# A nested-width attention layer rebuilt as a stream, with three ring banks and one result bank in every stream

## The edit

- The nested layer becomes a `Stream` of 64 steps (four batches of 16, two heads of 32 by 128 queries each, `rows=32`, no bias tiles). Scores contract over 32 rows, q isn't padded any more. Both normalizations of all 16 tiles are worked out once, ahead of the stream; the projections of the next batch and of the last one are jobs. The value bias is added where a result bank is copied out.
- Every stream has three ring banks in place of two and one result bank in place of two. ScalarE copies the result bank at the head of its step, ahead of its two copies and two exponentials; before, that came behind them.
- The fill of the DRAM tensor `sent` with zeros (9984 KB) is issued in the first attention layer, behind its weights, and no longer in the setup layer.
- Semaphores are cleared by four engines, a quarter each.
- In the deformable layer VectorE's share of the jobs comes one unit later, and GpSimd does `portion` ahead of `differences`.

```diff
@@ setup_layer, sync @@
             sp.wait_ge(x_in, 16)
-            sp.wait_ge(blank_ready, 1)
-            sp.dma_start(core.sent.rearrange("(j p) d -> p j d", p=P), ...).then_inc(core.cleared, 16)
@@ Stream.__init__ @@
-        self.ring = [s.ps(f"ring{i}", [P, 512]) for i in range(2)]
-        self.out = [s.ps(f"out_ps{c}", [P, S]) for c in range(2)]
+        self.rows, self.turns = rows, QT * 64 // rows
+        self.ring = [s.ps(f"ring{i}", [P, 512]) for i in range(3)]
+        self.out = s.ps("out_ps", [P, S])
+        self.scores_used = self.maxed if biased else self.exped
@@ Stream.open @@
-        if r >= 2:
-            who, count = self.uses[r - 2]
+        if r >= 3:
+            who, count = self.uses[r - 3]
@@ Stream.tensor, values @@
-                if n >= 2 * QT and n % QT == 0:
-                    pe.wait_ge(self.out_kept, n // QT - 1)
+                if n >= self.turns and n % self.turns == 0:
+                    pe.wait_ge(self.out_kept, n // self.turns)
+            q, at = n * QT // self.turns % QT, n % (self.turns // QT) * 2 * self.rows
             for t in range(NT // 2) if part == 0 else range(NT // 2, NT):
                 for j in range(2):
-                    last = nc.tensor.matmul(self.out[n // QT % 2][64 * j:64 * j + 64, n % QT * P:(n % QT + 1) * P], v(n, j, t),
+                    r = at + j * self.rows
+                    last = nc.tensor.matmul(self.out[r:r + self.rows, q * P:(q + 1) * P], v(n, j, t),
@@ Stream.scalar @@
         for n in range(self.first, self.end):
+            done = n - self.VALUES_LAG - 1
+            if self.alive(done) and done % self.turns == self.turns - 1:
+                act.wait_ge(self.valued, done + 1)
+                keep(done // self.turns, self.out).then_inc(self.out_kept, 1)
             for what, j in ("c0", "c1", "e0", "e1") if self.copies_first else ("c0", "e0", "c1", "e1"):
...
-            done = n - self.VALUES_LAG - 1
-            if self.alive(done) and done % QT == QT - 1:
-                act.wait_ge(self.valued, done + 1)
-                keep(done // QT, self.out[done // QT % 2]).then_inc(self.out_kept, 1)
@@ Stream.vector, maximum @@
+                if not self.biased:
+                    if u >= 8:
+                        dve.wait_ge(self.exped, u - 7)
+                    nc.vector.tensor_reduce(self.neg[:, u % 8:u % 8 + 1], self.scores[n % self.pairs * 2 + j][:], AX, ALU.max,
+                                            negate=True).then_inc(self.maxed, 1)
+                    continue
@@ thin_heads_layer, sync @@
             sp.dma_start(wv_sb[:], chunked(wv)).then_inc(w_in, 16)
+            if not full:
+                sp.wait_ge(w_in, 48)
+                sp.dma_start(core.sent.rearrange("(j p) d -> p j d", p=P), ...).then_inc(core.cleared, 16)
@@ nested_layer @@
+    SPAN, OS = DC * QT * 2, 3
+    steps = B * SPAN
+    def jobs(n):
+        b, at = n // SPAN + 1, n % SPAN
+        todo = []
+        if 0 <= b < B:
+            todo += [("x", b, c) for c in range(DC) if at == 5 + c]
+            todo += [("k", b, c) for c in range(DC) if at == 7 + c]
+            todo += [("q", b, c) for c in range(DC) if at == 9 + c]
+            todo += [("v", b, h) for h in range(2) if at == 11 + h]
+        if 2 <= b <= B + 1:
+            todo += [("proj", b - 2, e) for e in range(QT) if at == 4 + 3 * e]
+        return todo
...
-        att = TurnedAttention(s, DH, S)
+        st = Stream(s, S, steps, 5 - SPAN, SPAN, lambda n: S, jobs, probs=8, biased=0, rows=DH)
...
-            with pe.Fori(0, B) as b:
...
+            def rows(n, j):
+                return slice(DH * (n % 2 * 2 + j), DH * (n % 2 * 2 + j + 1))
+            st.tensor(nc, pe, core,
+                      lambda n, j: qT[n // SPAN % 2][rows(n, j), n // (2 * QT) % DC, n // 2 % QT * P:(n // 2 % QT + 1) * P],
+                      lambda n, j: kT[n // SPAN % 2][rows(n, j), n // (2 * QT) % DC, :],
+                      lambda n, j, t: v[n // SPAN % 2][:, t, ...], ready, values_ready, job)
...
-                    for h in range(HG):
-                        own = slice(h * DH, (h + 1) * DH)
-                        last = nc.scalar.activation(q_own[own, h, m, :], pj[m % 2][own, :], ACT.Identity,
-                                                    bias=cols[own, 0, m:m + 1], scale=QS)
+                return nc.scalar.activation(outT[c % OS][:], out[:], ACT.Identity, bias=cols[:, 2, c % DC:c % DC + 1])
...
@@ clear_semaphores @@
-            for made in Scope.used:
+            for made in Scope.used[0::4]:
                 pool.sem_clear(made)
...
+            for made in Scope.used[1::4]:
+                dve.sem_clear(made)
...
@@ deformable_layer @@
-                if u % UB == 4 and u // UB + 1 < B:
-                    differences(u // UB + 1)
                 if u >= 5 and (u - 5) % NK == NK - 1:
                     portion((u - 5) // NK)
+                if u % UB == 5 and u // UB + 1 < B:
+                    differences(u // UB + 1)
...
-                for key in settled(u, U + 6):
+                for key in settled(u, U + 6, 2):
```

More of the change, by code:

```diff
@@ L335, with __init__ @@
     HEADS, TURN_LAG, VALUES_LAG = 2, 2, 3
-    def __init__(self, s, nk, steps, first, tail, keys, jobs, probs=6, turned=4, biased=4, by_vector=("proj",), lead=0, copies_first=False):
+    def __init__(self, s, nk, steps, first, tail, keys, jobs, probs=6, turned=4, biased=4, by_vector=("proj",), lead=0, copies_first=False, rows=64):
         self.nk, self.steps, self.first, self.end = nk, steps, first, steps + tail
         self.keys, self.jobs, self.lead, self.copies_first = keys, jobs, lead, copies_first
-        self.deep, self.width = nk // 512, min(nk, 512)
-        self.pairs = 2 // self.deep
+        self.pairs = 2 // (nk // 512)
+        self.rows, self.turns = rows, QT * 64 // rows
+        self.scored, self.maxed, self.exped, self.divided = s.sem("scored"), s.sem("maxed"), s.sem("exped"), s.sem("divided")
         self.scores = [s.ps(f"scores{i}", [P, nk]) for i in range(2 * self.pairs)]
-        self.ring = [s.ps(f"ring{i}", [P, 512]) for i in range(2)]
-        self.out = [s.ps(f"out_ps{c}", [P, S]) for c in range(2)]
+        self.ring = [s.ps(f"ring{i}", [P, 512]) for i in range(3)]
+        self.out = s.ps("out_ps", [P, S])
         self.probs = [s.sb(f"probs{i}", [P, nk]) for i in range(probs)]
@@ L374, in bank @@
     def bank(self, key):
-        return self.ring[self.use[key] % 2]
+        return self.ring[self.use[key] % 3]
     def open(self, pe, key):
         r = self.use[key]
-        if r >= 2:
-            who, count = self.uses[r - 2]
+        if r >= 3:
+            who, count = self.uses[r - 3]
             pe.wait_ge(self.kept if who == "kept" else self.taken, count)
-        return self.ring[r % 2]
+        return self.ring[r % 3]
     def tensor(self, nc, pe, core, q, k, v, ready, values_ready, job):
@@ L649, in _ @@
             sp.dma_start(wv_sb[:], chunked(wv)).then_inc(w_in, 16)
+            if not full:
+                sp.wait_ge(w_in, 48)
+                sp.dma_start(core.sent.rearrange("(j p) d -> p j d", p=P),
+                             core.blank[:].unsqueeze(1).broadcast_to([P, core.sent.shape[0] // P, D])).then_inc(core.cleared, 16)
             if full:
@@ L2160, in jobs, with settled @@
             return found
-        def settled(u, end):
-            return jobs(u) if u < 0 else jobs(u - 1) if 1 <= u <= U else ends if u == end else []
+        def settled(u, end, lag=1):
+            return jobs(u) if u < 0 else jobs(u - lag) if lag <= u < U + lag else ends if u == end else []
         ends = [("turn", B - 1, 0), ("turn", B - 1, 1)] + [("proj", B - 1, q) for q in range(QT)]
@@ L2629, in widths @@
         return [(c, min(P, m - c * P)) for c in range((m + P - 1) // P)]
+    def jobs(n):
[9 more added lines that the diff above has]
+        return todo
     with ExitStack() as ctx:
         s = Scope(nc, ctx, "l3n")
-        outer, inner = Norm(s, "outer"), Norm(s, "inner")
-        att = TurnedAttention(s, DH, S)
+        st = Stream(s, S, steps, 5 - SPAN, SPAN, lambda n: S, jobs, probs=8, biased=0, rows=DH)
         w = s.sb("w", [P, 4, DC, D])
[L2636 to L2643, removed]
+        cols, bo, ones = s.sb("cols", [P, 5, DC]), s.sb("bo", [1, D]), s.sb("ones", [1, P])
+        xn, xnT = s.sb("xn", [P, QT, D]), s.sb("xnT", [P, DC, S])
+        qT, kT, v = [[s.sb(f"{n}{i}", shape) for i in range(2)] for n, shape in (("q", [P, DC, S]), ("k", [P, DC, S]), ("v", [P, QT, D]))]
+        outT = [s.sb(f"outT{i}", [P, S]) for i in range(OS)]
+        stats, mv = s.sb("stats", [P, T, 6]), s.sb("mv", [P, T, 2])
+        std, rstd, again = s.sb("std", [P, T]), s.sb("rstd", [P, T]), s.sb("again", [P, T])
+        scale, shift = s.sb("scale", [P, T]), s.sb("shift", [P, T])
+        w_in, cols_ready, spread_ready, std_ready, xn_ready = s.sem("w_in"), s.sem("cols"), s.sem("spread"), s.sem("std"), s.sem("xn")
         NW = 16 * 10
@@ L2648, in _, with job @@
```

(171 more changed lines are left out.)

18 lines of the change are left out of this document (7 added, 11 removed).

## The program it belongs to

```python
def _layernorm(x, w, b): ...          # eps 1e-5, inside the layer; x arrives already normalized once
for e in range(4):
    xe = x[:, e * 128:(e + 1) * 128, :]
    xn = _layernorm(xe, norm_w, norm_b)
    m = 256 // 2 ** e
    xm = xn[..., :m]
    qs.append(xm @ q_w[:, :m].T + q_b)   # k, v likewise
q, k, v = (concatenate(...).reshape(b, 512, 8, 32).transpose(0, 2, 1, 3))
attn = softmax(einsum('bhqd,bhkd->bhqk', q, k) * 256 ** -0.5)
attn_out = einsum('bhqk,bhkd->bhqd', attn, v)
for e in range(4):
    xm = attn_out[:, e * 128:(e + 1) * 128, :m]
    outs.append(pad(xm @ o_w[:m, :m].T + o_b[:m]) + x_block)
```

## Baseline

| | |
|---|---|
| median of 3 runs | 4729.25 us (4722.85 to 4731.79) |
| the profiled execution | 4720.98 us, span 4719.1 us |
| TensorE (PE) busy | 3659.5 us, 78% |
| VectorE (DVE) busy | 2633.7 us, 56% |
| ScalarE (ACT) busy | 2131.2 us, 45% |
| GpSimd (POOL) busy | 657.0 us, 14% |
| nested layer with the store | 4291 to 4719 us of the span |

### Its profile

One profiled execution on the slowest core, in us unless ns is written; L12 is line 12 of the kernel. 1 busy time (PEld: TensorE's weight loads), 2 busy tenths in 40 slices (PEclk: granted clock), 3 DMA queues, 4 the chain that ended last, 5 costly groups with the idle time before them and its releaser, 6 DMA issues. The chain is left out here.

```text
span 4719.1 us, 60282 instructions
## 1 busy us (share of the span) xinstructions
PE 3659.5 (78%) x21518; PEld 2005.2 (42%) x21518; DVE 2633.7 (56%) x5720; ACT 2131.2 (45%) x3846; POOL 657.0 (14%) x431
## 2 busy tenths in 40 slices
PE   5996899958998945661899986688468777776887
PEld 2443334324554534551455555588422222113444
DVE  3661577758777742224566565100269787884554
ACT  3553344525555501110566664122137676664554
POOL 0000100000000005223000000311315444440000
PEclk8997999969999957995999998699779888887887
DMA  4000100010000003662000000377434333340000
GB/s 134 1 1 7 34 1 1 1 37 1 1 1 1 1 7 135 219 215 90 6 6 1 2 1 1 142 274 275 163 99 157 122 137 123 135 141 17 0 0 18
DMA packets 149970, 319.48 MB, mean 68 GB/s; under 512 B 19031, under 2 KB 74120, under 8 KB 144712
## 3 DMA queue, kind: packets, MB, share of 16 engines
q1 hardware_dynamic: 125176, 172.09, 11.0%
q0 software_dynamic: 24528, 143.91, 8.5%
HBM read 277.14 MB, written 38.80 MB: 67 GB/s over the span
## 5 line engine op out<-in xcount | busy, mean ns | idle before, releaser
L2327 PE MATMUL l3x_rb<-l3x_tents,l3x_kv 128*32 128x512 f32 x2560 | 355.7, 658 | 189.7 <-ACT l3x_tents L2419 187.8
L2419 ACT ACTIVATE l3x_tents<-l3x_tents 128x2048 f32<-128x2048 f32 x240 | 454.9, 1916 | 4.6 <-DVE l3x_tents L2493 4.6
L2493 DVE TENSOR_SCALAR l3x_tents<-l3x_ixb,l3x_loc 128x2048 f32<-128x2048 f32 x320 | 418.8, 1356 | 34.7 <-DMA l3x_under<-spots 34.6
L2237 POOL TENSOR_SCALAR l3x_under<-l3x_under,l3x_bounds 128x512 f32<-128x512 f32 x80 | 293.9, 3675 | 354.3 <-DMA l3x_under<-spots 354.3
L482 DVE CUSTOM_DVE_ANT_0 l2x_biased<-l2x_scores,l2x_added 128x1024 f32<-128x1024 f32 x128 | 151.5, 1221 | 217.8 <-PE l2x_scores L394 217.6
L840 ACT ACTIVATE lb_probs<-lb_tb,lb_mcol 128x512 f32<-128x512 f32 x256 | 174.9, 687 | 196.3 <-DVE lb_tb L910 107.7
L894 DVE CUSTOM_DVE_ANT_0 lb_vb<-lb_vb,lb_added 128x512 f32<-128x512 f32 x256 | 176.1, 695 | 100.7 <-PE lb_vb L723 99.1
L2327 PEld LDWEIGHTS l3x_rb<-l3x_tents,l3x_kv 128*32 128x32 f32 x2560 | 63.6, 115 | 394.9 <-ACT l3x_tents L2419 258.5
L890 DVE TENSOR_REDUCE la_tops<-la_vb 128x1 f32<-128x512 f32 x256 | 160.2, 683 | 111.0 <-PE la_vb L723 110.1
L1580 ACT ACTIVATE l2e_hs<-l2e_bank,l2e_w 128x128 f32<-128x128 f32 x312 | 89.0, 368 | 288.0 <-PE l2e_bank L1534 288.0
L446 ACT ACTIVATE l2x_probsT<-l2x_ring 128x512 f32<-128x512 f32 x256 | 139.2, 595 | 151.9 <-PE l2x_ring L407 151.6
(11 more groups left out here) (555 smaller groups left out, 8373.0 us busy)
## 6 DMA issues: line engine op xcount, KB each, us to landing
l3x_ixb<-spots SPq DMA_DIRECT2D x80, 1024.0 KB, 4.8
l3x_under<-spots SPq DMA_DIRECT2D x320, 64.0 KB, 4.3
sent<-core_blank SPq DMA_DIRECT2D x1, 9984.0 KB, 31.7
l1e_xt<-sent SPq DMA_DIRECT2D x78, 128.0 KB, 4.4
made<-l1e_ys SPq DMA_DIRECT2D x78, 128.0 KB, 1.7
l2e_xt<-sent SPq DMA_DIRECT2D x39, 128.0 KB, 8.3
made<-l2e_ys SPq DMA_DIRECT2D x39, 128.0 KB, 1.7
setup_ctx<-in_ctx SPq DMA_DIRECT2D x1, 2048.0 KB, 8.4
```

What stands on the lines that cost most here:

```text
L2237: nc.gpsimd.tensor_scalar(under[u % IB][:], under[u % IB][:], bounds[:, 0:1], bounds[:, 1:2], ALU.max, ALU.min).then_inc(by_under, 1)
L2327: last = nc.tensor.matmul(t[32 * j:32 * (j + 1), :], kv[b % 2][:, n, HG * g + j, :], tents[u % TB][:, n, j, :], start=(n == 0), stop=False)
L2419: nc.scalar.activation(tents[u % TB][:, t].rearrange("p j q -> p (j q)"), tents[u % TB][:, t].rearrange("p j q -> p (j q)"), ACT.Relu).the ...
L2493: nc.vector.tensor_scalar(tents[u % TB][:, t].rearrange("p j q -> p (j q)"), ixb[u % IB][:].rearrange("p j q -> p (j q)"), loc[:, t:t + 1] ...
```

## Expected

The prediction took TensorE to bound the kernel almost everywhere that the change acts. Savings of 88 us (nested layer), 18 us (first weights), 6 us (clears) and 6 us (other streams) made 118 us: 4611 us, range 4575 to 4655.

## On the chip

Run time went down by 5.0%.

The changed kernel took 4486.54 us (median of 4 runs, 4484.82 to 4510.82) beside 4730.52 us for the kernel before: a ratio of 0.9498, 95% interval 0.9464 to 0.9533.

A forecast was written before the change was run, and what follows sets the result against it.

The forecast's parts named there:

- The prediction's term for this layer: Nested layer: as a stream it takes about 340 us where it took 428 us, so 88 us saved.
- the turnarounds go and attention itself gains little: Nested layer: the 45 us turnaround of each batch goes; 64 attention steps still cost TensorE 224 us.
- a step of TensorE: Nested stream, two heads: scores 1.1 us, transposes 1.25 us, value products 1.1 us, together 3.5 us.
- 5% of gaps: Nested stream: an allowance of 5% for gaps on steps and jobs, giving 281 us.
- 40 us up to the first scores: Nested layer's start: 15 us to the first work and 25 us of first projections at the low clock.
- Jobs: Nested stream: jobs at full clock add about 11 us a batch, 44 us.
- end: Nested layer's end: 18 us of tail and store.
- The third ring bank and the single result bank: Two other streams: the third bank removes part of the small gaps, the single result bank returns some; 6 us saved.
- gives some back: Two other streams: the single result bank loses part of the third ring bank's gain; 6 us saved remain.
- The first weights: Kernel's start: weights that TensorE awaits 29.14 us behind the fill of `sent` come about 18 us earlier.
- The clearing of semaphores between layers: Between layers: the clears shrink from 8.94 us at the worst, 6 us saved in all.
- The strongest way to the other side: Result bank: 56 handovers each stall TensorE over 2.2 us, taking back 123 us, kernel about 4735 us; slower: 0.04.

## Review

### Why the kernel gained twice what was forecast

The direction was right. The forecast sum was 118 us, the measured gain 244 us, and its largest error is a whole layer that was left out. That error isn't the only one: with the layer's 62 us added the forecast would have been 4549 us, still 63 us above the measured time.

**Main cause.** The nested layer became 125 us shorter (427.9 to 302.5 us with the store), about half of the gain. With that layer alone put back, the kernel took 4622.68 us and the layer 428.9 us. Two things make it up. Between two batches TensorE had stretches of 45 us with 31.7 us of work at 0.53 of its clock; as jobs between attention steps the same projections run at the full clock, and a batch costs 64 us in place of 59 + 45. And scores that contract over 32 rows, two heads at once, take 1.13 us a step and not 1.88 us: with zero-padded queries in the same stream the kernel was 44 us and the layer 48.7 us longer. The Trainium skill, in "TensorE: Matmul & The Clock Gate", section "Why this matters for your kernels", says that products over 32 rows put in distinct row groups run concurrently, while one alone takes as long as one over 128 rows. The trace agrees with that: a single score instruction lasted 636 ns over 32 rows and 613 ns over 128 rows, and yet four narrow ones took 1.13 us and four wide ones 1.88 us.

By place, read from the two traces and not tried one by one, three turnarounds of 45 us became about 40 us of jobs, the start went from 47 to 31 us, four attention stretches of 59 us became 64 steps of 3.35 us (236 to 214 us), and the end went from 10 to 17 us. So about 110 of the 125 us lie in the turnarounds and the start. The attention itself gained only 22 us, although the narrow scores save twice that in the stream: the value products of two heads take 1.26 us a step there, where the loop before did those of four units (head by 128 queries) in 1.08 us.

**The prediction's term for this layer, 88 us for 125 us.** That the turnarounds go and attention itself gains little was right; three sizes were off. It took 3.5 us for a step of TensorE; the changed kernel has 3.35 us, 10 us in 64 steps. It added 5% of gaps, 13 us, for which it had no row; there are none, TensorE was busy 64.00 of 64.00 us in the windows of the second and third batch, in which ScalarE (44 us) and VectorE (38 us) had room. And it took 40 us up to the first scores, where 31 us pass. Jobs (44 us) and end (18 us) came out as about 40 and 17 us.

**The deformable layer, priced at nothing, gave 62 us.** This was the step that failed: the prediction began with TensorE as the limit almost everywhere that the change acts, and its sum had no term for this layer, where two edits looked like reordering. TensorE wasn't the limit there: in the layer's loop it waited 181.8 us for ScalarE's interpolation weights. The kernel before had VectorE stand 59.5 us for two of TensorE's products, each asked for one unit after TensorE was given it, and each such stand delayed the interpolation weights that ScalarE and then TensorE need next. With VectorE's lag of two units taken back the layer was 36.4 us longer, with GpSimd's order taken back 15.9 us, with both 61.9 us (874.3 us, the old length); with the same code there the layer varied by 8 us. GpSimd was busy 14% of the span, 41% of this layer, and still cost 16 us, as a wait at the head of its queue held back values that VectorE was to sum.

**The third ring bank and the single result bank, put at 6 us in the two other streams, gave about 18 us.** The resampler gained 22.6 us besides its clear: with two ring banks it was 16.4 us longer, and with two ring and two result banks 22.6 us. Why the second result bank made it longer and not shorter is open. The rotary attention lost 5.0 us, as the prediction's "gives some back" has it: TensorE waited in 15 of its 32 handovers of the result bank, 15.6 us in all, and with two result banks these waits are gone and the layer was 3.3 us shorter.

**The first weights, 18 us forecast, gave 24 us.** The fill of 9984 KB no longer stands ahead of them, and the first products start at 28.11 us and not at 50.52 us; the wait left is 6.75 us. **The clearing of semaphores between layers, 6 us forecast, gave 9 us** over three places: VectorE goes on 3.1, 1.3 and 2.6 us after the layer before and not 8.9, 2.3 and 4.6 us. Neither was tried by itself, they are read from the two traces.

**The strongest way to the other side**, that each of the 56 handovers of the single result bank stalls TensorE for over 2.2 us, was priced from no row. The stall exists, but only in the rotary attention does it count: 15 waits of 1.0 us on average, the longest of 2.03 us, where ScalarE had two copies of projections to do ahead of the result bank. In the resampler it was 3.1 us in three waits, and in the nested layer, where a bank is handed over once in eight steps and ScalarE is idle a third of the time, 0.2 us in 200 us.

**What stays open.** Whether the head of ScalarE's step matters: a copy at its end with one result bank would wait for transposes that TensorE issues after the products that wait for the copy, so it wasn't tried. With the old two ring and two result banks the place of the copy was worth nothing in the resampler: 710.3 us with it at the head, and 716.2 us less 5.9 us for the clear with it at the end. The 77 to 82 us that are not the narrow products weren't split by a run into turnarounds, start and end. And the 6.2 us by which the resampler was longer with a second result bank aren't explained.

### What to carry to other kernels

Where an engine's queue holds work on another engine's product, look how long after the producer's slot it stands; one step behind it was too close here, a stall in every batch, and it hit whatever that engine fed next. So every line of a diff that moves a wait is priced by the list of waits of its own stage, and an engine with a low busy share isn't left out. Work between two full stretches cost its whole length here, 45 us, and not its 31.7 us of busy time at the low clock: moved into a stream in which the other engines have room, it cost its products at the full clock, about 10 us a batch.

### What the runs showed of the hardware

- TensorE's granted clock was 0.50 over the 33 us of first projections with 29.87 us busy, and 0.99 to 1.00 from the next 64 us window on; in the three old turnarounds it was 0.53 to 0.55.
- Four score instructions of 512 columns over 32 rows, for two heads in neighbouring row groups, took 1.13 us; four over 128 rows 1.88 us. The gain is 1.66, not 2, though one instruction alone lasted about the same, 636 and 613 ns.
- Layers that no edit touched differed by up to 16 us between kernels of the same code there (536 to 552 us; the deformable layer 804 to 813 us), so that a difference of some microseconds in the total says nothing without the stage's own length.
